# The folded weight matrix of a LoRA feed-forward kernel made by Strassen's seven products instead of eight

### Which function is being tuned?

```python
def cond(x, ids, W, Wr, A, B):                 # 1024 x 1024
    base = einsum('btd,od->bto', x, W)
    logits = einsum('btd,ed->bte', x, Wr) + one_hot(ids) * 5.0
    gates = softmax of the top 2 logits, put back on their experts
    h = einsum('btd,erd->bter', x, A)
    return base + 2.0 * einsum('bter,bte,eor->bto', h, gates, B)

def ffn(y, lora_A, lora_B, W, bias, lora_weights):
    h = einsum('bsd,nrd->nbsr', y, lora_A)
    lora_out = einsum('nbsr,nor->bso', h, lora_B * 2 * lora_weights)
    return einsum('bsd,od->bso', y, W) + bias + lora_out

out = x + ffn(cond(x, ids, cond_W, Wr, A, B), lora_A, lora_B, ffn_W, bias, lora_weights)
```

### Which lines change?

The making of M is itself put into Strassen's seven products, on pairs of W's row blocks (p and p + 4, for p = 0 to 3) and on the quadrants Y of F. P1 and P2 (`p1`, `p2`) give the quadrant B11, and the other five (`m_products`) are accumulated in three banks so that B11, T1 to T4, B22 and B21 come out of the banks and of a few sums with them. A pair of row blocks takes 7 products of 12 matmuls where before it took 4 blocks of 24. BF keeps its 48 matmuls, in four groups of 12.

VectorE makes the sums U1 to U4 of F's quadrants and, for each pair, the four sums V1 to V4 of W's blocks (`sum_v`). All of these are split too. ScalarE fills banks with sums so far (`set_q`, `set_w`) and copies the quadrant Y21 out of PSUM (`back_ft`), since U4 needs it after its banks are taken. VectorE fills the third bank with a difference (`set_v`), which P6 and P7 wait for. T3, T1 and T4 are now read from the banks. GpSimd makes the low parts of W0 to W2 and B, then half of U4 and the low part of X22 for p = 1 to 3, each of the last after a read of PSUM by ScalarE. The orders of all engines are rewritten, and buffers, loads and semaphores follow them. The products of x are as before, except for waits of the first two pairs and the order around the first.

```diff
--- before.py
+++ after.py
...
+T_KINDS = ("T1", "T3", "T2", "T4")
+V_PLACE = {"V4": "T3", "V2": "T2", "V3": "T1", "V1": "T4", "X22": B21}
+M_OPERANDS = (B21, B22) + T_KINDS
+M_LEFT = {"P3": "V4", "P6": "V2", "P7": "V3", "P5": "V1", "P4": "X22"}
+M_RIGHT = {"P3": "Y22", "P6": "U2", "P7": "U3", "P5": "U1", "P4": "U4"}
...
+M_PRODUCTS = [(0, "P3"), (0, "P6"), (0, "P7"), (0, "P5"), (1, "P3"), (1, "P6"), (1, "P7"), (0, "P4"), (1, "P5"),
+              (2, "P3"), (1, "P4"), (2, "P6"), (2, "P7"), (2, "P5"), (3, "P3"), (2, "P4"),
+              (3, "P6"), (3, "P7"), (3, "P4"), (3, "P5")]
+M_MADE = [(0, "T3"), (0, "T2"), (0, "T1"), (0, B22)]
+for _p in range(1, KH):
+    M_MADE += [(_p - 1, "T4"), (_p - 1, B21), (_p, "T3"), (_p, "T2")]
+    M_MADE += [(_p, "T1")] if _p + 1 < KH else [(_p, B21), (_p, "T1"), (_p, B22), (_p, "T4")]
+    M_MADE += [(_p, B22)] if _p + 1 < KH else []
+M_LO = M_MADE[:1] + [M_MADE[2], M_MADE[1]] + M_MADE[3:]
...
+        def q_bank(p):
+            return ps[:, 3 * (p % 2), :]
+        def v_bank(p):
+            return ps[:, 3 * (p % 2) + 1, :]
+        def w_bank(p):
+            return ps[:, 3 * (p % 2) + 2, :]
...
+            def load_v(p):
+                for name, block, half in (("V4", p, 1), ("V2", p, 0), ("V1", p + KH, 0), ("X22", p + KH, 1)):
+                    sp.dma_start(v_raw(p, name), w_blocks[block, :, halves[half]]).then_inc(v_loaded[p], 16)
...
+            def back_ft(*chunks):
+                    act.wait_ge(ft0_lo, c + 1)
+                    nc.scalar.activation(f_raw[0][c // 2][:, halves[c % 2]], ps[:, FT_BANK[0, c], :], ACT.Copy)\
+                      .then_inc(ft_back, 1)
...
+            def copy_p1():
+                act.wait_ge(p1_done, 1)
+                nc.scalar.activation(minus_p2(0), ps[:, 0, :], ACT.Copy).then_inc(p1_copied, 1)
+            def copy_p2(p):
+                act.wait_ge(p2_done, p + 1)
+                nc.scalar.activation(minus_p2(p), ps[:, p, :], ACT.Copy, scale=-1.0).then_inc(minus_p2_copied, 1)
+            def read_b11(p):
+                act.wait_ge(p1_done, p + 1)
+                act.wait_ge(p2_done, p + 1)
+                nc.scalar.activation(m_part(p, B11, 0), ps[:, p, :], ACT.Copy).then_inc(b11_read, 1)
+                nc.scalar.activation(b11_raw(p), ps[:, p, :], ACT.Copy).then_inc(b11_read, 1)
...
+            def set_q(p):
+                if p == 0:
+                    act.wait_ge(minus_p2_made, 1)
+                    act.wait_ge(b11_lo_done, 1)
+                elif p == 1:
+                    act.wait_ge(b11_lo_done, KH)
+                else:
+                    act.wait_ge(m_lo_done, m_lo_at(p - 2, "T1"))
+                    act.wait_ge(b22_summed, p - 1)
+                nc.scalar.activation(q_bank(p), minus_p2(p), ACT.Copy).then_inc(q_set, 1)
+            def set_w(p):
+                act.wait_ge(m_product, m_product_at(p, "P6"))
+                if p == 0:
+                    act.wait_ge(b11_lo_done, 3)
+                elif p == 1:
+                    act.wait_ge(ft_added, len(FT_ADDED))
+                else:
+                    act.wait_ge(m_lo_done, m_lo_at(p - 2, "T4"))
+                    act.wait_ge(b21_summed, p - 1)
+                nc.scalar.activation(w_bank(p), q_bank(p), ACT.Copy).then_inc(w_set, 1)
...
+            pool.wait_ge(w_front_lo, 1)
+            lo_w("W0", start=KH)
+            lo_w("W1")
+            lo_w("W2")
+            lo_w("B")
+            pool.wait_ge(v_set, 2)
+            lo_u4(0)
+            for p in range(1, KH):
+                pool.wait_ge(m_hi_done, m_made_at(p - 1, "T4"))
+                lo_v(p, "X22")
...
+            def lo_b11(p):
+                dve.wait_ge(b11_read, 2 * p + 2)
+                nc.vector.tensor_tensor(m_part(p, B11, 1), ps[:, p, :], m_part(p, B11, 0).bitcast(f32), sub)\
+                  .then_inc(b11_lo_done, 1)
+            def first_minus_p2():
+                dve.wait_ge(p1_copied, 1)
+                dve.wait_ge(b11_read, 2)
+                nc.vector.tensor_tensor(minus_p2(0), minus_p2(0), b11_raw(0), sub).then_inc(minus_p2_made, 1)
+            def u1(q):
+                dve.wait_ge(ft_added, FT_ADDED[1, 2 * q + 1])
+                nc.vector.tensor_tensor(y_piece(u1_raw, q), f_raw[1][q][:, :], f_raw[0][q][:, :], sub)\
+                  .then_inc(u_summed, 1)
+            def u3(q):
+                dve.wait_ge(u_summed, nth(U_SUMS, "U1", q))
+                dve.wait_ge(ft_added, FT_ADDED[1, KH + 2 * q + 1])
+                nc.vector.tensor_tensor(f_raw[1][q][:, :], f_raw[1][2 + q][:, :], f_raw[1][q][:, :], sub)\
+                  .then_inc(u_summed, 1)
+            def u2(q):
+                dve.wait_ge(u_summed, nth(U_SUMS, "U3", q))
+                dve.wait_ge(ft0_lo, KH)
+                nc.vector.tensor_tensor(f_raw[0][q][:, :], f_raw[1][q][:, :], f_raw[0][q][:, :], add)\
+                  .then_inc(u_summed, 1)
+            def u4(q):
+                dve.wait_ge(u_summed, nth(U_SUMS, "U2", q))
+                dve.wait_ge(ft_back, FT_BACK[0, KH + 2 * q + 1])
+                nc.vector.tensor_tensor(f_raw[0][2 + q][:, :], f_raw[0][2 + q][:, :], f_raw[0][q][:, :], sub)\
+                  .then_inc(u_summed, 1)
...
+            def sum_v(p):
+                dve.wait_ge(v_loaded[p], 64)
+                nc.vector.tensor_tensor(v_raw(p, "V3"), v_raw(p, "V2"), v_raw(p, "V1"), sub).then_inc(v_summed, 1)
+                dve.wait_ge(v_summed, v_summed_at(p, "V3"))
+                nc.vector.tensor_tensor(v_raw(p, "V1"), v_raw(p, "V1"), v_raw(p, "X22"), add).then_inc(v_summed, 1)
+                dve.wait_ge(v_summed, v_summed_at(p, "V1"))
+                nc.vector.tensor_tensor(v_raw(p, "V2"), v_raw(p, "V1"), v_raw(p, "V2"), sub).then_inc(v_summed, 1)
+                dve.wait_ge(v_summed, v_summed_at(p, "V2"))
+                nc.vector.tensor_tensor(v_raw(p, "V4"), v_raw(p, "V4"), v_raw(p, "V2"), sub).then_inc(v_summed, 1)
...
+            def set_v(p):
+                dve.wait_ge(m_product, m_product_at(p, "P3"))
+                if p == 0:
+                    dve.wait_ge(b11_lo_done, 2)
+                elif p == 1:
+                    dve.wait_ge(ft_added, len(FT_ADDED))
+                else:
+                    dve.wait_ge(m_lo_done, m_lo_at(p - 2, "T3"))
+                    dve.wait_ge(t2_summed, p - 1)
+                nc.vector.tensor_tensor(v_bank(p), minus_p2(p), q_bank(p), sub).then_inc(v_set, 1)
+            def sum_t2(p):
+                dve.wait_ge(m_hi_done, m_made_at(p, "T3"))
+                if p >= 1:
+                    dve.wait_ge(m_lo_done, m_lo_at(p - 1, "T2"))
+                    dve.wait_ge(b21_summed, p)
+                nc.vector.tensor_tensor(t2_raw[:, :], v_bank(p), b11_raw(p), add).then_inc(t2_summed, 1)
+            def sum_b22(p):
+                dve.wait_ge(m_hi_done, m_made_at(p, "T1"))
+                dve.wait_ge(t2_summed, p + 1)
+                if p >= 1:
+                    dve.wait_ge(m_lo_done, m_lo_at(p if p == KH - 1 else p - 1, B21))
+                nc.vector.tensor_tensor(b_raw[:, :], q_bank(p), t2_raw[:, :], add).then_inc(b22_summed, 1)
+            def sum_b21(p):
+                if p + 1 < KH:
+                    dve.wait_ge(m_hi_done, m_made_at(p, "T4"))
+                    dve.wait_ge(m_lo_done, m_lo_at(p, B22))
+                else:
+                    dve.wait_ge(m_product, m_product_at(p, "P4"))
+                    dve.wait_ge(m_lo_done, m_lo_at(p - 1, B21))
+                    dve.wait_ge(t2_summed, p + 1)
+                nc.vector.tensor_tensor(b_raw[:, :], w_bank(p), t2_raw[:, :], add).then_inc(b21_summed, 1)
...
+            add_ft(0, 0, 1, 2, 3)
+            lo_ft0(*range(KD))
+            add_ft(1, 0, 1)
+            lo_b11(0)
+            first_minus_p2()
+            add_ft(1, 2, 3, 4, 5, 6)
+            u1(0)
+            add_ft(1, 7)
+            u1(1)
+            u3(0)
+            u3(1)
+            lo_w3()
+            lo_y("Y22", 0)
+            lo_y("Y22", 1)
+            lo_b11(1)
+            sum_v(0)
+            u2(0)
+            lo_v(0, "V4")
+            lo_v(0, "V2")
+            u2(1)
+            lo_y("U3", 0)
+            lo_b11(2)
+            lo_bf_part(0)
+            lo_y("U2", 0)
+            lo_y("U2", 1)
+            set_v(0)
+            lo_b11(3)
+            lo_y("U3", 1)
+            lo_v(0, "V3")
+            lo_y("U1", 0)
+            lo_y("U1", 1)
+            lo_v(0, "V1")
+            sum_v(1)
+            lo_v(0, "X22")
+            lo_v(1, "V4")
+            sum_t2(0)
+            lo_m(0, "T3")
+            u4(0)
+            u4(1)
+            lo_v(1, "V2")
+            lo_v(1, "V3")
+            set_v(1)
+            sum_b22(0)
+            lo_m(0, "T1")
+            lo_bf_part(1)
+            lo_m(0, "T2")
+            lo_y("U4", 1)
+            lo_v(1, "V1")
+            lo_m(0, B22)
+            for p in range(1, KH - 1):
+                sum_v(p + 1)
+                lo_v(p + 1, "V4")
```

(347 more changed lines are left out.)

676 lines of the change are left out of this document (275 added, 401 removed).

### What did one profiled run look like?

One profiled execution on the slowest core, in us unless ns is written; L12 is line 12 of the kernel. 1 busy time (PEld: TensorE's weight loads), 2 busy tenths in 40 slices (PEclk: granted clock), 3 DMA queues, 4 the chain that ended last, 5 costly groups with the idle time before them and its releaser, 6 DMA issues.

```text
span 325.3 us, 4118 instructions
## 1 busy us (share of the span) xinstructions
PE 320.0 (98%) x1532; PEld 267.9 (82%) x1532; DVE 184.4 (57%) x418; ACT 93.7 (29%) x164; POOL 30.4 (9%) x23
## 2 busy tenths in 40 slices
PE   8999999999999999999999999999999999999996
PEld 6688888888888888988888888898898898888884
DVE  4855176454630499868808816826844853871621
ACT  2965243333431534323203202311311320320000
POOL 0268150202210000000000000000000000000000
PEclk9999999999999999999999999999999999999999
DMA  7693022022011436174064064053233315310012
GB/s 286 253 320 111 1 66 64 1 64 66 24 40 66 133 129 221 39 226 162 2 226 161 2 194 170 26 162 131 97 114 144 131 58 197 135 64 34 32 46 83
DMA packets 16661, 36.48 MB, mean 112 GB/s; under 512 B 2818, under 2 KB 3842, under 8 KB 16642
## 3 DMA queue, kind: packets, MB, share of 16 engines
q1 hardware_dynamic: 16640, 36.22, 32.2%
q10 hardware_dynamic: 2, 0.00, 0.0%
HBM read 27.83 MB, written 8.39 MB: 111 GB/s over the span
## 4 chain that ended last, share of the span: by engine, by line
PE 96%; DMA 2%; DVE 0%; issue 0%; SPq 0%; ACT 0%
PE ps L1050 47%; PE ps L988 9%; PE ps L987 9%; PE ps L990 9%; PE ps L1039 9%; PE ps L1061 2%; PE ps L1059 2%; PE ps L1060 2%; DMA lora<-in_lora_ab 2%; PE ps L934 1%; PE ps L931 1%; PE ps L925 1%; PE ps L949 1%; PE ps L953 1%; PE ps L958 1%; PE ps L1070 1%
## 5 line engine op out<-in xcount | busy, mean ns | idle before, releaser
L827 DVE TENSOR_TENSOR x_nat<-ps,x_nat 128x512 f32<-128x512 f32 x56 | 38.5, 691 | 72.4 <-PE ps L1061 62.1
L1050 PE MATMUL ps<-diff,x_S 128*128 128x512 f32 x288 | 68.6, 393 | 0.0
L1050 PEld LDWEIGHTS ps<-diff,x_S 128*128 128x128 f32 x288 | 53.5, 188 | 11.0
L987 PE MATMUL ps<-f_hi,w_lo 128*128 128x512 f32 x136 | 52.9, 389 | 0.0
L988 PE MATMUL ps<-f_lo,w_hi 128*128 128x512 f32 x136 | 52.9, 389 | 0.0
L1050 PE MATMUL ps<-direct,x_A 128*128 128x512 f32 x192 | 44.8, 389 | 0.0
L1050 PEld LDWEIGHTS ps<-direct,x_A 128*128 128x128 f32 x192 | 36.0, 188 | 7.5
L413 ACT ACTIVATE x_S<-raw_S 128x512 fp32r<-128x512 f32 x32 | 19.0, 626 | 57.0 <-PE ps L1050 46.5
L990 PE MATMUL ps<-f_hi,w_hi 128*128 128x512 f32 x136 | 33.6, 389 | 0.0
L1039 PEld LDWEIGHTS ps<-aw,raw_A 128*128 128x128 f32 x256 | 30.7, 190 | 0.5
L1039 PE MATMUL ps<-aw,raw_A 128*128 128x136 f32 x256 | 30.9, 279 | 0.0
(11 more groups left out here) (109 smaller groups left out, 334.8 us busy)
## 6 DMA issues: line engine op xcount, KB each, us to landing
raw_A<-in_xt SPq DMA_DIRECT2D x32, 256.0 KB, 3.0
x_nat<-in_xn SPq DMA_DIRECT2D x16, 512.0 KB, 4.0
out_t<-x_nat SPq DMA_DIRECT2D x32, 256.0 KB, 2.2
raw<-in_w_blocks SPq DMA_DIRECT2D x9, 512.0 KB, 3.5
raw<-in_ffn_w SPq DMA_DIRECT2D x8, 512.0 KB, 7.0
lora<-in_lora_ab SPq DMA_DIRECT2D x2, 512.0 KB, 4.6
bias_row<-in_bias SPq DMA_DIRECT2D x1, 512.0 KB, 4.4
aw<-in_a SPq DMA_DIRECT2D x1, 512.0 KB, 5.8
```

The costliest lines, as they stand in the source:

```text
L827: nc.vector.tensor_tensor(quarter, ps[:, 3 * (q % 2) + bank, :], quarter, add).then_inc(done, 1)
L987: nc.tensor.matmul(dst, lo[:, c, :], f_hi[h][:, c, :], start=(c == 0), stop=False)
L1050: ins = nc.tensor.matmul(dst, x[:, i, c, :], right(RIGHT[name], c, j), start=(first and n == 0), stop=(n == 3 * KH - 1), skip_group_check= ...
```

### What were the times without the change?

| | before |
|---|---|
| time, median of 3 | 327.05 us |
| profiled execution | 327.13 us, its span 325.3 us |
| TensorE (PE) busy | 320.0 us (98%) |
| VectorE (DVE) busy | 184.4 us (57%) |
| ScalarE (ACT) busy | 93.7 us (29%) |
| GpSimd (POOL) busy | 30.4 us (9%) |
| chain that ended last | PE 96%, DMA 2% |
| chain, lines of `m_block` (L987, L988, L990) | 9% each |
| chain, line of the products of x (L1050) | 47% |

### Did it help?

Change in run time: -3.0%.

The changed kernel took 316.89 us as the median of 4 runs (316.71 to 317.94), the kernel before 327.03 us: a ratio of 0.9697, 95% interval 0.9675 to 0.9719. That is 10.1 us less.

A forecast was written before the change was run, and what follows sets the result against it. The prediction took TensorE to bound the kernel where M is made, with VectorE binding nearly as hard after the change. It summed 327.05 - 10.6 + 4.5 = 321.0 us, range 317.5 to 325.5.

The forecast's parts named there:

- 4.5 us more in which TensorE waits for VectorE: Making of M: 2.5 us for one wait for `set_v` plus 2 us for VectorE's general lateness, added to the time.
- the gain on TensorE: Making of M: 48 fewer matmuls of 512 columns, all on the path, at about 0.22 us each: minus 10.6 us.
- the 2.5 us wait for the bank of P6 and P7: Pair 1: P6 follows directly on P3 and needs `set_v`, so TensorE waits about 2.5 us.
- 2 us for VectorE's general lateness: End of making M: VectorE's leftover work runs into the first pair of x; 2 us given to its lateness.
- the forecast's 80 narrow and 18 wide operations: VectorE's work on M: about 55 + 24 us against some 41 before, about 40 us more.
- The forecast's way to the other side: M stage: VectorE's operations stretch by a sixth, it ends some 12 us later than TensorE would; about 329 us; slower 0.09.
- VectorE binds nearly as hard: Making of M: VectorE busy for some 78 us of a stretch of about 76, binding nearly as hard as TensorE.
- the products of x keep their time: Behind 140 us: the products of x keep their 185 us, with slack on VectorE.

### Why the time came out below the forecast

The forecast was 321.0 us (317.5 to 325.5), made of 10.6 us less for TensorE's matmuls and 4.5 us more in which TensorE waits for VectorE. The first term held and the second did not: TensorE, at 316.89 us, waited for VectorE nowhere. The range began at 317.5 us, above the 327.05 - 10.6 = 316.4 us of a kernel without such waits, so it had no room for this case.

**The main cause.** The kernel went from 327.03 to 316.89 us because TensorE, which set the time before and sets it after, has 48 matmuls of 512 columns fewer to do: 48 x 0.2267 = 10.9 us. With 48 such matmuls put back into the changed kernel, and nothing else, it took 327.83 us, 10.8 us more than the changed kernel measured again (317.01 us, on another chip; the kernel before took 327.16 us on the one and 327.19 us on the other). The 34 us of VectorE's busy time that the change adds (184.4 to 218.4 us) cost TensorE no recorded wait: the list of its waits has two entries after, of 1.5 and 0.7 us, both in the first six microseconds and neither for VectorE.

**Right: the gain on TensorE.** The forecast counted 48 matmuls at 0.22 us, 10.6 us; 24 matmuls take 5.44 us in the traces, so it is 10.9.

**Wrong: the 2.5 us wait for the bank of P6 and P7.** The forecast said that P6 of pair 1 follows directly on P3 of pair 1 and so must wait until VectorE has filled a bank from P3's result (`set_v`). That was a misreading of the code: the first loop over the products runs to P3 of pair 1, and a group of 12 matmuls of BF stands between it and P6. The timeline of TensorE after, P3's last four, BF's first and last four, P6's first:

```profile
62.27 1.08 PE L1359 MATMUL ps<-Y_hi,diff 128*128 128x512 f32 x4
63.19 0.39 PE L1359 MATMUL ps<-U_hi,b_lo 128*128 128x512 f32 x1
...
65.00 1.07 PE L1359 MATMUL ps<-U_hi,b_hi 128*128 128x512 f32 x4
65.91 0.39 PE L1359 MATMUL ps<-U_hi,diff 128*128 128x512 f32 x1
```

and VectorE's in the same microseconds:

```profile
61.32 2.35 DVE L887 TENSOR_TENSOR f_raw<-f_raw,f_raw 128x1024 f32<-128x1024 f32 x2
63.58 1.29 DVE L915 TENSOR_TENSOR diff<-V_raw,diff 128x512 fp32r<-128x512 f32 x2
64.79 0.69 DVE L929 TENSOR_TENSOR ps<-minus_p,ps 128x512 f32<-128x512 f32 x1
65.39 0.68 DVE L947 TENSOR_TENSOR b_raw<-ps,t_raw 128x512 f32<-128x512 f32 x1
```

P3's last matmul starts at 62.27 + 3 x 0.2267 = 62.95 us and BF's first at 63.19. VectorE fills the bank from 64.79 to 65.48 us, which is after P3 and in the shade of BF's matmuls; P6 starts at 65.91. With the BF group moved ahead of P3 the wait appeared, of 0.95 us, and the kernel took 317.83 us: the step was wrong both in the order and in its size.

**Wrong: 2 us for VectorE's general lateness.** The forecast priced each VectorE operation at its own duration, 0.691 us, and wide ones of 1,024 columns at up to 1.38 us. The traces show that an operation that waits for nothing starts before the recorded end of the one ahead, so what it costs in a dense stretch is its pitch, the time from one start to the next. Of the kernel after, four operations in VectorE's timeline (start, length of all), and two groups by line, the narrow and a wide one:

```profile
11.76 2.49 DVE L840 TENSOR_TENSOR Y_lo<-f_raw,Y_hi 128x512 fp32r<-128x512 f32 x4
```

```profile
L840 DVE TENSOR_TENSOR Y_lo<-f_raw,Y_hi 128x512 fp32r<-128x512 f32 x4 | 2.5, 684 | 0.0
...
L887 DVE TENSOR_TENSOR f_raw<-f_raw,f_raw 128x1024 f32<-128x1024 f32 x2 | 2.4, 1217 | 0.0
```

Four operations of 128x512 take 2.49 us together, so the pitch is (2.49 - 0.68) / 3 = 0.60 us and not 0.69; two of 128x1024 take 2.35 us together (at 61.32 us above) with 1.22 us each, a pitch of 1.13 us. "Vector Engine (DVE) Microarchitecture Reference" of the Trainium skill (Measured stream behaviour on trn2) gives 1.0417 ns per column and about 75 ns per instruction after overlap. An estimate from it is 608 and 1,142 ns; the pitches agree. At these pitches an estimate for the forecast's 80 narrow and 18 wide operations is 80 x 0.60 + 18 x 1.13 = 68 us, where it had put 79. In the trace after, the same 98 operations have recorded lengths of 79.9 us in all, as forecast, but hold VectorE for 72.0 us from start to start; the 4 us above the estimate are operations that wait for the one ahead (0.72 us apart) and some that ran longer (L867, 1.72 us for 1.21). VectorE was then near its limit (53.6 of the 56 us from 24 to 80 us in the trace after) but on time for every product, and 2 us of lateness became none. That the pitch is what kept it on time is worked out and not tested by a run: from 24.28 us to the end of that bank's filling at 65.48 us there are 47 operations, and laid end to end with their recorded lengths they would have ended 3.0 us later, against a margin of 0.43 us before P6. The forecast's way to the other side, operations stretched by a sixth, gives 78 x 7/6 - 76 = 15 us by its own figures and not the 12 it said; VectorE held up no product at all.

**Right in the main: VectorE binds nearly as hard.** The forecast had VectorE busy for 78 us of work in a stretch of 76 us; it was busy for 71.5 of the 76 us from 24 to 100 us. The margin is small. With four more operations ahead of that bank's filling, about 2.8 us of work, TensorE waited 2.3 us, its clock fell for a while behind the wait, and the kernel took 320.99 us, 4.0 us more. GpSimd's late subtractions are held back in the changed kernel by semaphores. With these waits taken out, one of them ran beside VectorE's in SBUF, two of VectorE's took 3.49 us in place of 1.29, and the kernel took 318.28 us. So of the change's parts the tie of GpSimd is worth 1.3 us, and the changed kernel would not have had its full gain without it.

**Right: the products of x keep their time.** From the first product of x to the end of the span it is 209.2 us before and after.

**What is left, 0.8 us.** The gain is 10.1 and not 10.9 us, and with equal matmuls the changed kernel is 0.7 us slower than the one before (0.3 to 1.1 by the interval). About 0.3 us lies where M is made. The rest is consistent with the beginning: the first matmul of F starts at 5.54 and 5.28 us in the two traces of the changed kernel (5.13 to 5.36 us in those of its variants) and at 4.81 us before, and some matmuls there run at the lower clock (last section). What causes this was not tried, the new order of loads included.

### What carries over to other kernels?

Count work added to an engine beside the bottleneck by its pitch in a dense stretch, not by the mean of single operations, and then look for its tightest handoff, the place where its result is ready the shortest time before the bottleneck needs it. Here an engine 96% busy (53.6 of 56 us) cost the bottleneck nothing; at the tightest handoff looked at, 12 matmuls that did not need the result gave it the time, and it came 0.43 us early. Before a wait is forecast from the written order, write out the slices of the loops that make it. A wait of a bottleneck engine can cost more than its length: 2.3 us of it cost 4.0 us at the median here, since TensorE's clock fell behind it in three of four runs.

### What did the hardware show that was not expected?

In the kernel with four more operations on VectorE, a wait of TensorE of 2.3 us was followed by 3.4 us at half the clock, though matmuls had run again since 66.81 us, 1.6 us before their starts lay further apart. This brought the cost of the four operations from 2.4 to 4.0 us. One of its four runs kept the full clock and took 319.00 us, the others 320.58 to 322.01. A wait of 1.7 us in the kernel with GpSimd's waits taken out, and one of 0.8 us in the kernel with the BF group moved, had no such sequel in their traces.

The granted clock of the windows can miss a low clock at the beginning. TensorE before (start, length), the first matmuls of F:

```profile
4.81 1.19 PE L925 MATMUL ps<-bf_hi,af_hi 128*128 128x512 f32 x2
5.80 0.56 PE L931 MATMUL ps<-bf_hi,af_lo 128*128 128x512 f32 x1
...
6.44 0.40 PE L931 MATMUL ps<-bf_hi,af_lo 128*128 128x512 f32 x1
```

and after:

```profile
5.54 1.19 PE L1299 MATMUL ps<-bf_hi,af_hi 128*128 128x512 f32 x2 [0.70 <-ACT af_hi L434]
6.53 0.63 PE L1305 MATMUL ps<-bf_hi,af_lo 128*128 128x512 f32 x1
6.96 0.68 PE L1308 MATMUL ps<-bf_lo,af_hi 128*128 128x512 f32 x1
...
10.42 0.62 PE L1308 MATMUL ps<-bf_lo,af_hi 128*128 128x512 f32 x1
10.85 0.43 PE L1299 MATMUL ps<-bf_hi,af_hi 128*128 128x512 f32 x1
```

Before, matmuls start 0.24 us apart from 6.20 us on; after, 0.43 us apart (6.53, 6.96) until 10.85 us, and about 0.23 us from there. The windows give a granted clock of 1.00 for both. The traces tell why: their record of the clock begins only with the full level, at 6.15 us before and at 10.91 us after, and the time ahead of it counts as full. So "full in all 40 slices" does not hold for the first microseconds of either kernel. In the changed kernel measured again the record begins at 8.47 us, and in the one with the BF group moved ahead of P3 at 6.53 us, so this varies by run. By the chains of waits the same matmul, the first of P2 of pair 1, started at 24.30, 23.08 and 22.74 us in these three traces, a spread of 1.6 us, as much as some of the effects asked for here.
